# Cross-attention with LayerNorm: half of the score banks begun by ScalarE instead of by a TensorE pass, maximum sweeps in a bank pair of their own, normalising on GpSimd

### Which function is being tuned?

```python
def ref(q, k, v, W_qs, W_ks, W_vs, fc_w, fc_b, ln_g, ln_b):   # q = x, k = v = ctx
    residual = q
    qh = (q @ W_qs).reshape(B, Lq, 16, 64)
    kh = (k @ W_ks).reshape(B, 1024, 16, 64)
    vh = (v @ W_vs).reshape(B, 1024, 16, 64)
    attn = jnp.einsum('bqhd,bkhd->bhqk', qh, kh) / 8
    attn = softmax(attn, axis=-1)
    out = jnp.einsum('bhqk,bkhd->bqhd', attn, vh).reshape(B, Lq, 1024)
    x = out @ fc_w + fc_b + residual
    mu = jnp.mean(x, axis=-1, keepdims=True)
    var = jnp.mean(jnp.square(x - mu), axis=-1, keepdims=True)
    return (x - mu) * jax.lax.rsqrt(var + 1e-5) * ln_g + ln_b
```

### What was edited?

- The score bank pair of every odd key tile is first written by ScalarE with minus the maximum (`seed_scores`, a copy of 128x1024 from SBUF), and the three products are added on top of it; the fourth TensorE pass stays for the even key tiles only.
- What ScalarE copies is made once a phase: a TensorE product (`spread_max`) and a copy of it to SBUF (`keep_seed`).
- The sweeps have a pair of banks of their own, shared with projections, `max`, `out` and the seed. One sweep stands before a group's scores and one behind them; five groups at the start have a third. The rest of the ring is one bank, `single`.
- The denominators are copied to SBUF by ScalarE, VectorE takes their reciprocal in four quarters, and GpSimd normalises and makes the low part. The output projection of a phase comes two phases later; that of the last phase but one stands behind the loop, before the last denominators.

```diff
+def sweeps_of(gg):
+    return [FIRST + 3 * gg + i for i in range(3)] if gg < EXTRA else [2 * gg + FIRST + EXTRA + i for i in range(2)]
...
         heads = pb("heads")
-        aux = [pb(f"aux{i}") for i in range(RING)]
+        pair = pb("pair", 1024)
+        single = pb("single")
...
         @block.gpsimd
         def _(eng):
...
+            def normalise(n):
+                eng.wait_ge(heads_kept, n + 1)
+                eng.wait_ge(recip_done, QT * (n + 1))
+                eng.tensor_tensor(o_norm[:, :], o_raw[:, :], den[:, :], ALU.mult).then_inc(norm_done, 1)
+            def heads_lo(n):
+                eng.wait_ge(o_hi, n + 1)
+                eng.tensor_tensor(o_part[1][:, :], o_norm[:, :], o_part[0][:, :].bitcast(F32),
+                                  ALU.subtract).then_inc(o_lo, 1)
...
+            eng.wait_ge(aux_done, USE["out", PHASES - 3, 1] + 1)
+            split_wo(PHASES - 2)
+            heads_lo(PHASES - 2)
             eng.wait_ge(aux_done, USE["out", PHASES - 2, 1] + 1)
             split_wo(PHASES - 1)
+            normalise(PHASES - 1)
+            heads_lo(PHASES - 1)
...
         @block.tensor
         def _(eng):
...
+            def spread_max(n):
+                to = take(("seed", n))
+                eng.wait_ge(negrow_done, n + 1)
+                for head in range(2):
+                    last = nc.tensor.matmul(to[:, head * 512:(head + 1) * 512], half_ones[head][:, :],
+                                            negrow[n % 2][:, :, :].rearrange("p t c -> p (t c)"),
+                                            start=True, stop=True)
+                last.then_inc(aux_done, 1)
             def scores(c):
...
-                if c + AHEAD - 2 < SWEEPS * PHASES:
-                    eng.wait_ge(piece_done, c + AHEAD - 1)
+                with_seed = kt % 2 == 1
+                if with_seed:
+                    eng.wait_ge(seeded, c // 2 + 1)
+                elif c:
+                    eng.wait_ge(exp_done, c - 1)
...
-                if kt == 0:
-                    eng.wait_ge(negrow_done, n + 1)
-                for head in range(2):
+                if not with_seed:
...
-            sweep(8)
-            sweep(9)
+            spread_max(0)
             for n in range(PHASES):
                 for g in range(BLOCKS):
                     c = KT * n + 2 * g
+                    sweeps = sweeps_of(BLOCKS * n + g)
+                    sweep(sweeps[0])
                     scores(c)
                     scores(c + 1)
+                    sweep(sweeps[1])
                     if g == 0 and prepares(n):
                         project_q(n + 2)
                         project_k(n + 2, 0)
...
+                    if g == 1 and n >= 2:
+                        project_out(n - 2, 0)
+                        project_out(n - 2, 1)
+                    if g == spread_group(n):
+                        spread_max(n + 1)
...
-                    sweep(c + AHEAD)
-                    sweep(c + AHEAD + 1)
                     times_v(c)
                     times_v(c + 1)
                     if g == 0 and n:
                         denominators(n - 1)
+                    for s in sweeps[2:]:
+                        sweep(s)
+            project_out(PHASES - 2, 0)
+            project_out(PHASES - 2, 1)
             denominators(PHASES - 1)
             project_out(PHASES - 1, 0)
             project_out(PHASES - 1, 1)
...
         @block.scalar
         def _(eng):
...
+            def keep_denominators(n):
+                eng.wait_ge(aux_done, USE["den", n] + 1)
...
+                nc.scalar.activation(den[:, :], bank(("den", n))[:, :], ACT.Copy).then_inc(den_kept, 1)
+            def keep_seed(n):
+                eng.wait_ge(aux_done, USE["seed", n] + 1)
+                nc.scalar.activation(seed[n % 2][:, :, :], pair[:, :].rearrange("p (h q) -> p h q", h=2),
+                                     ACT.Copy).then_inc(seed_kept, 1)
+            def seed_scores(c):
...
+                if c >= 2:
+                    eng.wait_ge(exp_done, c - 1)
...
+                nc.scalar.activation(st[c % 2][:, :].rearrange("p (h q) -> p h q", h=2), seed[n % 2][:, :, :],
+                                     ACT.Copy).then_inc(seeded, 1)
...
         @block.vector
         def _(eng):
...
+            def reciprocals(n, t):
+                part = den[:, t * P:(t + 1) * P]
+                eng.wait_ge(den_kept, n + 1)
+                nc.vector.reciprocal(part, part).then_inc(recip_done, 1)
```

More of the change, by code:

```diff
@@ L20 @@
 SWEEPS = 2 * QT
-AHEAD = SWEEPS + 2
+FIRST = SWEEPS
+EXTRA = 5
 GROUPS = PHASES // 2
@@ L26 @@
 TURNS = CC + 2 * CC
-RING = 3
+PAIR, SINGLE = (0, 1), (2,)
 def prepares(n):
@@ L42, in turns_second @@
     return 1 <= n <= TURNS // 2
-def uses_in_order():
[L47 to L50, removed]
-    for n in range(PHASES):
[L52 to L68, removed]
@@ L71, with spread_group, turn_group @@
-ORDER = uses_in_order()
-USE = {key: i for i, key in enumerate(ORDER)}
+def sweeps_of(gg):
+    return [FIRST + 3 * gg + i for i in range(3)] if gg < EXTRA else [2 * gg + FIRST + EXTRA + i for i in range(2)]
+def spread_group(n):
+    return None if n + 1 == PHASES else 3 if n == 0 else 2
+def turn_group(n):
+    return None if n + 1 == PHASES else 3 if n == 0 else 1
+def uses_in_order():
+    start = [("turn", 0, g) for g in range(TURNS)]
+    start += [("q", 0), ("k", 0, 0), ("k", 0, 1)]
+    start += [("v", 0, j) for j in range(QT)]
+    start += [("q", 1), ("k", 1, 0), ("k", 1, 1)]
+    order = [(key, (i % 3,)) for i, key in enumerate(start)]
+    order += [(("max", 0), (2,)), (("seed", 0), PAIR)]
+    for n in range(PHASES):
+        for g in range(BLOCKS):
+            sweeps = [(("sweep", s), PAIR) for s in sweeps_of(BLOCKS * n + g) if s < SWEEPS * PHASES]
+            order += sweeps[:2]
+            if g == 0 and prepares(n):
+                order += [(("q", n + 2), SINGLE), (("k", n + 2, 0), (0,))]
+            if g in (1, 3) and values_of(n):
+                order += [(("v", values_of(n), 2 * (n % 2) + g // 2), SINGLE)]
+            if g == 2 and prepares(n):
+                order += [(("k", n + 2, 1), SINGLE)]
+            if g == turn_group(n):
+                order += [(("max", n + 1), (0,))]
+            if g == 1 and n >= 2:
+                order += [(("out", n - 2, 0), (1,)), (("out", n - 2, 1), (0,))]
+            if g == spread_group(n):
+                order += [(("seed", n + 1), PAIR)]
+            if g == 3 and turns_second(n):
+                order += [(("turn", 1, 2 * (n - 1)), (0,)), (("turn", 1, 2 * (n - 1) + 1), (1,))]
+            if g == 0 and n:
+                order += [(("den", n - 1), SINGLE)]
+            order += sweeps[2:]
+    last = PHASES - 1
+    return order + [(("out", last - 1, 0), (0,)), (("out", last - 1, 1), (1,)), (("den", last), SINGLE),
+                    (("out", last, 0), (0,)), (("out", last, 1), (1,))]
@@ L75, in build, with uses_before @@
+ORDER = uses_in_order()
+PLACE = dict(ORDER)
+USE = {key: i for i, key in enumerate(key for key, _ in ORDER if key[0] != "sweep")}
+def uses_before():
+    holder, before = {}, {}
+    for key, banks in ORDER:
+        before[key] = sorted({holder[i] for i in banks if i in holder})
+        holder.update((i, key) for i in banks)
+    return before
+BEFORE = uses_before()
 def build(nc, x, ctx_in, W_qs, W_ks, W_vs, fc_w, fc_b, ln_g, ln_b, out):
@@ L107, in build @@
         mask = sb("mask", [P, QT, P])
+        seed = [sb(f"seed{s}", [P, 2, LQ]) for s in range(2)]
         o_raw = sb("o_raw", [P, LQ])
+        den = sb("den", [P, LQ])
+        o_norm = sb("o_norm", [P, LQ])
         o_part = [sb(f"o_{part}", [P, LQ], F32R) for part in ("hi", "lo")]
@@ L113, in build @@
         ones_r = sb("ones_r", [P, P], F32R)
+        half_ones = [sb(f"half_ones{head}", [P, P], F32R) for head in range(2)]
         stats = sb("stats", [P, B * QT, 6])
@@ L127, in bank, with sweep_banks @@
         def bank(key):
-            return aux[USE[key] % RING]
+            at = PLACE[key]
+            return single if at == SINGLE else pair[:, at[0] * 512:(at[-1] + 1) * 512]
+        def sweep_banks(s):
+            return st[s % 2] if s < FIRST else pair
         x_in = [sem(f"x_in{b}") for b in range(B)]
@@ L134, in build @@
         consts_zero, consts = sem("consts_zero"), sem("consts")
-        neg_zero, ones_set = sem("neg_zero"), sem("ones_set")
+        ones_set = sem("ones_set")
+        neg_zero, half_zero = sem("neg_zero"), sem("half_zero")
         y_init = sem("y_init")
@@ L165, in emptied @@
                 "v": lambda: (v_kept, QT * n + key[2] + 1),
-                "den": lambda: (o_lo, n + 1),
+                "den": lambda: (den_kept, n + 1),
                 "out": lambda: (y_done, 2 * n + key[2] + 1),
                 "max": lambda: (negrow_done, n + 1),
+                "seed": lambda: (seed_kept, n + 1),
+                "sweep": lambda: (piece_done, n + 1),
             }[kind]()
@@ L302, in _ @@
```

(176 more changed lines are left out.)

63 lines of the change are left out of this document (22 added, 41 removed).

### What does the profiler show before the change?

How to read it: one execution, slowest core, us unless ns; L and a number is a source line. 1 busy time by engine, 2 the same in 40 slices (tenths; PEclk the granted TensorE clock), 3 DMA queues, 4 the chain that set the end, 5 groups by cost and what they waited for, 6 DMA issues and landing times.

```text
span 505.1 us, 6935 instructions
## 1 busy us (share of the span) xinstructions
PE 473.1 (94%) x2784; PEld 280.2 (55%) x2784; DVE 316.6 (63%) x335; ACT 201.9 (40%) x253; POOL 337.6 (67%) x207
## 2 busy tenths in 40 slices
PE   4989999999999999999999989999999999989932
PEld 4755566566556656655655656555565665534412
DVE  3665475666856566585756657576766668675345
ACT  3333444354344434434434344443443443444410
POOL 4516757696675867867586866878488765767951
PEclk9999999999999999999999999999999999999975
DMA  8400010000100000000100001000100000000101
GB/s 280 133 4 1 21 32 21 13 22 0 32 21 12 22 25 28 1 10 22 32 22 12 21 1 34 19 10 22 32 21 12 1 1 12 1 12 0 53 0 42
DMA packets 14799, 13.41 MB, mean 27 GB/s; under 512 B 1072, under 2 KB 13744, under 8 KB 14768
## 3 DMA queue, kind: packets, MB, share of 16 engines
q1 hardware_dynamic: 14768, 12.98, 8.1%
HBM read 11.93 MB, written 1.05 MB: 26 GB/s over the span
## 4 chain that ended last, share of the span: by engine, by line
PE 88%; DVE 4%; POOL 3%; ACT 2%; DMA 1%; issue 1%; POOLq 0%; SPq 0%; DVEq 0%; ACTq 0%
PE heads L438 22%; PE st L418 19%; PE aux L353 14%; PE aux L377 10%; PE st L396 8%; PE st L424 5%; PE aux L459 5%; POOL ksum L279 3%; PE aux L447 3%; ACT probs L564 2%; PE aux L344 1%; DMA y<-in_x 1%; DVE piece L641 1%; DVE aux L662 1%; DVE stats L688 1%
## 5 line engine op out<-in xcount | busy, mean ns | idle before, releaser
L279 POOL TENSOR_TENSOR ksum<-ksum,probs 128x1024 f32<-128x1024 f32 x96 | 228.4, 2379 | 96.8 <-ACT probs L564 89.6
L564 ACT ACTIVATE probs<-st 128x1024 f32<-128x1024 f32 x128 | 127.1, 1027 | 174.8 <-PE st L424 174.3
L641 DVE TENSOR_REDUCE piece<-st 128x2 f32<-128x1024 f32 x128 | 150.9, 1220 | 57.5 <-PE st L396 57.5
L438 PE MATMUL heads<-probs,v 128*64 128x512 f32 x512 | 124.1, 605 | 0.8 <-ACT probs L564 0.8
L438 PEld LDWEIGHTS heads<-probs,v 128*64 128x64 f32 x512 | 30.8, 136 | 61.2 <-issue 57.6
L279 POOL TENSOR_TENSOR ksum<-probs 128x1024 f32<-128x1024 f32 x16 | 38.2, 2391 | 38.5 <-ACT probs L564 38.5
L418 PE MATMUL st<-q_hi,k_hi 64*128 64x512 f32 x256 | 59.2, 456 | 3.5 <-DVE piece L641 3.1
L662 DVE RECIPROCAL aux<-aux 128x512 f32<-128x512 f32 x16 | 53.9, 3367 | 13.2 <-PE aux L447 13.0
L418 PEld LDWEIGHTS st<-q_hi,k_hi 64*128 64x128 f32 x256 | 24.5, 183 | 62.4 <-DVE piece L641 41.2
L396 PE MATMUL st<-k_hi,q_hi 64*128 64x512 f32 x256 | 49.6, 453 | 3.5 <-ACT probs L564 2.2
L418 PE MATMUL st<-q_lo,k_hi 64*128 64x512 f32 x256 | 51.5, 391 | 0.0
(11 more groups left out here) (69 smaller groups left out, 605.7 us busy)
## 6 DMA issues: line engine op xcount, KB each, us to landing
wqk_raw<-in_L_xattn_W_qs SPq DMA_DIRECT2D x16, 128.0 KB, 2.1
wqk_raw<-in_L_xattn_W_ks SPq DMA_DIRECT2D x16, 128.0 KB, 2.3
ctx_raw<-in_ctx SPq DMA_DIRECT2D x4, 512.0 KB, 7.1
wv_raw<-in_L_xattn_W_vs SPq DMA_DIRECT2D x8, 256.0 KB, 3.2
wo_raw<-in_L_xattn_fc_w SPq DMA_DIRECT2D x16, 128.0 KB, 2.0
y<-in_x SPq DMA_DIRECT2D x2, 512.0 KB, 5.7
out<-y SPq DMA_DIRECT2D x2, 512.0 KB, 2.8
fcb_row<-in_L_xattn_fc_b SPq DMA_DIRECT2D x1, 128.0 KB, 6.9
```

Source lines behind the costliest of these rows:

```text
L279: eng.tensor_tensor(ksum[n % 2][:, :, :], left[:, :, :], probs[c % 4][:, :, :], ALU.add).then_inc(ksum_done, 1)
L438: last = nc.tensor.matmul(heads[head * DH:(head + 1) * DH, :], v[n // 2 % 2][:, kt, at:at + DH], probs[c % 4][:, head, :], start=(kt == 0) ...
L564: nc.scalar.activation(probs[c % 4][:, :, :], st[c % 2][:, :].rearrange("p (h q) -> p h q", h=2), ACT.Exp).then_inc(exp_done, 1)
L641: nc.vector.tensor_reduce(piece[n % 2][:, half, :, qt], st[s % 2][:, :].rearrange("p (h k) -> p h k", h=2), AX.X, ALU.max, negate=True).th ...
```

### How long did it take before?

| | |
|---|---|
| time, median of 3 (lowest, highest) | 507.66 us (507.1, 508.24) |
| profiled execution: its time, its span | 506.96 us, 505.1 us |
| PE busy | 473.1 us, 94% of the span |
| DVE busy | 316.6 us, 63% |
| ACT busy | 201.9 us, 40% |
| POOL busy | 337.6 us, 67% |
| PE on the chain that ended last | 88% |

### What was predicted before the run?

TensorE was taken to bound the kernel from the start to about 440 us. The terms -7.4 - 7 + 9 + 2 gave about -3.5 us, so 504 us was predicted, range 497 to 512.

### Did it help?

Change in run time: +14.4%.

The changed kernel takes 580.93 us (580.49 to 581.31) against 507.69 us before: a ratio of 1.144, 95% interval 1.142 to 1.146. It is 73.2 us slower, where 504 us had been forecast and 512 us was the upper bound.

A forecast was written before the change was run, and what follows sets the result against it.

The forecast's parts named there:

- The step that failed: In the dense stretch: ScalarE copies of about 5.7 us a phase and added GpSimd work hide behind a fully busy TensorE.
- The other side that the prediction named: Sweeps shed nothing and TensorE waits 0.1 us a group for reductions, giving about 514 us; chance of slower 0.32.
- The gain in the dense stretch: Up to about 440 us, TensorE-bound: 7.4 us from fewer passes plus 7 us from the order of the sweeps.
- passes left out: Each phase: four pairs of passes go, two full products come, saving 0.46 us a phase, 7.4 us in 16.
- sweeps beside the scores: In 59 groups: sweeps placed beside the scores shed 0.12 us each, 7 us.
- The start: Before the dense stretch: a chain of seed product, copy and first seeding adds 2 us.
- The end: After GpSimd's last adds: delayed adds, later last denominators, the copy and slower GpSimd steps cost 9 us in all.

### Why was the prediction wrong?

**The main cause.** The kernel runs in 16 phases of four groups, and GpSimd splits each new set of weights into a high and a low part before TensorE multiplies by them. The 73.2 us come in the main from one placement in GpSimd's program order that the prediction does not mention. In the changed kernel GpSimd splits the next value weights behind its third add of a phase, instead of at the phase's head, while TensorE still asks for them in the second of the four groups. TensorE waits 8.4 us in each of seven phases, 58.5 us in all, and then works at the lower clock. With that split alone moved to a place behind the first add, the changed kernel took 514.75 us instead of 580.93. With that split alone moved back behind the third add, the kernel before took 563.44 us instead of 507.85, its median beside that run. By the traces the first of these removes 58.5 us of waiting and 14.0 us of TensorE's busy time (474.3 to 460.3), and adds 5.4 us to the waits for the low part of the heads (1.0 to 6.4): 67.1 us, against 66.8 in the spans.

**The step that failed** is the sentence that the added work of ScalarE and GpSimd "should hide", because GpSimd had only 21.7 us of work in 30. Work hides in spare time only where the order lets it run before somebody asks for its result. GpSimd's share was 65% in the slow kernel, less than the 67% before, and its work in a slow phase only 23.8 us of 37.7. A queue that runs in order has a deadline for each product, and the busy share says nothing of it. The range, 497 to 512 us, had no room for a missed deadline in every second phase; each one costs nearly 10 us. The other side that the prediction named, sweeps (the products from which the row maximum is taken) that wait for reductions in the bank pair they share, was real but small: 6.7 us in five waits of 1.3 to 1.4 us, each behind one of the five third sweeps of the start, and not 0.1 us in every group.

**A coupling by the DMA queue.** The loads of the next weights stand in one queue behind the load of the output weights, which waits for GpSimd to split the previous ones; the change moved that split to the next phase, and with it all later loads. GpSimd waits 30.3 us for the query and key weights in the changed kernel, where it waited 7.0 us before. The loads are issued by SyncE: output weights, value weights and query weights at 245.46, 245.84 and 246.32 us, right behind a split that ends at 245.44. The Trainium skill, "DMA: Bandwidth & Descriptors", section "Anatomy of one DMA — SWDGE (gpsimd) path", says that the DMA engines themselves don't wait on semaphores, but the issuing sequencer does before dispatch; the trace agrees for these loads of SyncE, whose issues stand back to back behind that split. Yet with the loads freed the kernel gained only 7 us (574.07 us), for behind its third add the split then waits for exponentials instead.

**The gain in the dense stretch was there, and waits took most of it.** Forecast were 7.4 us for passes left out and 7 us for sweeps beside the scores, 14.4 us. A group with a value projection fell from 6.24 to 5.84 us: 0.23 for the pass and 0.17 for the order, where 0.12 had been assumed. With the early split, from the first product with v to the last, TensorE's busy time fell from 438.5 us in the kernel before to 420.9, 17.6 us; its idle time in the same stretch rose from 5.2 to 19.0 us. Only 3.8 us arrived (439.9 us against 443.7). The prediction's sum had nothing for these waits: 6.7 us behind third sweeps, 6.4 us for the heads' low part, 4.0 us for exponentials.

The seeds, the copies of ScalarE into half of the score banks, were by themselves worth nothing: without them, and with the early split, the kernel took 514.42 us. They gained 4.2 us from the first product with v on and lost 3.4 us before it. In that stretch they left out 6.1 us of TensorE's work where 7.4 had been forecast, and added 1.9 us of idle time: 0.9 us in which the seed product waits for its row, and 1.0 us for exponentials. The latter lies mostly in the last groups, which neither a sweep nor a projection fills: there TensorE waits 0.48 us instead of 0.25, so the pass left out saves nothing. The missing 1.3 us of work was not isolated.

**The start and the end** were about right in sum. The start was forecast at 2 us and measured at 1.9 (first product with v at 41.41 us against 39.54, with the early split). That is partly luck: the chain of the seeds alone cost 3.4 us, and without it the first product with v came at 38.00 us, 1.5 us earlier than before. The end was forecast at 9 us: the last add ended 4.6 us behind the last product with v against 3.1, and from there to the end of the span it took 26.2 us against 18.8, together 8.9 us. With the last denominators ahead of the previous phase's output projection 4.7 us of that went, and the kernel took 510.07 us. The four parts, 1.9 - 3.8 + 1.5 + 7.4, give the 7.0 us by which the span with the early split stands above the one before. So without the missed deadline the change would still have been slower by 1.4%, and not faster by 0.7%: the terms for the ends were sized right, and the gain between them was given back by waits.

### What carries over to other kernels?

When a diff reorders an engine's queue, list for each product who asks for it and when, and add up what stands ahead of it in the queue, the waits included; a low busy share is no slack for a product with a deadline. Look at every moved line, above all at the small ones in loops that run each second phase. Here a DMA queue that waited for a split held back all loads behind it, so moving one split by a phase moved the other loads too. Add up the waits that a tighter order brings as carefully as the passes that it saves: here 17.6 us of saved work were met by 13.7 us of new idle time.

### What did the runs show of the hardware?

A wait of TensorE cost more than its length. Behind a wait of 5.6 us in the kernel before with the value split moved behind the third add, pairs of 128x256 products took 0.63 us instead of 0.40, at the lower of the two clock levels, and TensorE's busy time for the same instructions was 17.1 us longer in all, 2.4 us for each of seven waits. Between the changed kernel, with seven waits of 8.4 us, and the same kernel without them it was 14.0 us, 2.0 us per wait. The Trainium skill, "TensorE: Matmul & The Clock Gate", Part 1, says that the gate has two levels, 1.2 and 2.4 GHz, and that being idle lowers it; the rows agree, with 0.21 us between starts of 256 columns behind a wait and 0.12 us in the dense stretch.

GpSimd's adds of 128x1024 kept their 2.38 us with 39 us more work on GpSimd and 80 us more on ScalarE, so no contention between the engines showed in them.
